# The first feed-forward product of a graph transformer layer as three products of rounded parts, one turn later in the pipeline

## The diff under test

The weights W1 are split once a layer on VectorE into a rounded part and the rest, and the transposed rows are split for each group: ScalarE makes the rounded part, VectorE the rest. The up product becomes three products of these parts on TensorE (rounded x rounded, rounded x rest, rest x rounded) in one accumulation. Up and down come one turn later in the feed pipeline, and the stage has a turn more. In layers 1 to 3 the keys stage takes five edge steps instead of four, the feed stage 14 instead of 15. The parts share memory with tiles of other stages. The helpers are there before the change, in use by the experts:

```diff
--- before.py
+++ after.py
@@ -513,9 +513,9 @@
         X, stats, ie = keep["X"], keep["stats"], keep["ie"]
 
 
-        (big, hL), (w1, w2, uT) = k.share(
+        (big, hL), (w1, w2, uT, w1_high, w1_rest) = k.share(
             [("big", [128, NT, D]), ("hL", [128, 2, KC, T2])],
-            [("w1", [128, KC, FF]), ("w2", [128, FC, D]), ("uT", [128, 2, FC, T2])])
+            [("w1", [128, KC, FF]), ("w2", [128, FC, D]), ("uT", [128, 2, FC, T2]), ("w1_high", [128, KC, FF]), ("w1_rest", [128, KC, FF])])
         kT_all = big[:].rearrange("p t d -> p (t d)")[:, 0:KC * N].rearrange("p (k n) -> p k n", k=KC)
         wq, wk, wv, wo = (k.sb(n, [128, KC, D]) for n in ("wq", "wk", "wv", "wo"))
         ln = k.sb("ln", [128, 4, KC])
@@ -528,8 +528,9 @@
         shifts = k.sb("shifts", [P, NT])
         xhat = k.sb("xhat", [P, 2, 2, D])
         hT = k.sb("hT", [128, 2, KC, T2])
-        kexp = k.sb("kexp", [128, 2, KC, T2])
-        kt = k.sb("kt", [P, 2, 2, D])
+        (kexp,), (hT_rest,) = k.share([("kexp", [128, 2, KC, T2])], [("hT_rest", [128, 2, KC, T2])])
+        (kt_whole,), (hT_high,) = k.share([("kt", [128, 2, 2, D])], [("hT_high", [128, 2, KC, T2])])
+        kt = kt_whole[0:P]
         vt = k.sb("vt", [P, 2, 2, D])
         kmaxs, ksums = k.sb("kmaxs", [128, KC, NG]), k.sb("ksums", [128, KC, NG])
         kmax, kbias = k.sb("kmax", [128, KC]), k.sb("kbias", [128, KC])
@@ -569,7 +570,8 @@
         up_in_psum, gelu_done = ([k.sem(f"{n}{f}") for f in range(FC // 2)] for n in ("up_in_psum", "gelu_done"))
         down_in_psum, down_taken = pair("down_in_psum"), pair("down_taken")
         bias_added = k.sem("bias_added")
-        wf_loaded = k.sem("wf_loaded")
+        wf_loaded, w_high_done, w_split = k.sem("wf_loaded"), k.sem("w_high_done"), k.sem("w_split")
+        h_high_done, h_split = pair("h_high_done"), pair("h_split")
 
         E = E_LOCAL * P
         NSTEP = E_LOCAL // STEP
@@ -599,10 +601,10 @@
         edge_done, gap_ready, p_ready, carry_taken, rows_done = (k.sem(n) for n in ("edge_done", "gap_ready", "p_ready", "carry_taken", "rows_done"))
 
         PHASES = ("keys", "values", "queries", "feed")
-        TURNS = {"keys": NG + 3, "values": NG, "queries": NG + 2, "feed": NG + 3}
+        TURNS = {"keys": NG + 3, "values": NG, "queries": NG + 2, "feed": NG + 4}
         AHEAD = {"keys": 1, "values": 0, "queries": 0, "feed": 1}
         REST = {"keys": 5, "values": 1, "queries": 1, "feed": 1}
-        SHARES = {"keys": 4, "values": 5, "queries": 3, "feed": 15}
+        SHARES = {"keys": 5, "values": 5, "queries": 3, "feed": 14}
         FIRST = {"queries": 4, "feed": NSTEP - (L - 1) * sum(SHARES.values()) - 4}
         HEAVY = STEP // 2
 
@@ -918,7 +920,16 @@
                     dve.wait_ge(xT_in_psum[b], seen((l + 1) * uses[b]))
                 give_shift()
                 dve.wait_ge(wb_loaded, seen((l + 1) * (16 * 4)))
-                written_out(l, NG, [(3, residual(6, down_in_psum, down_taken, b2, res2_done))], *edges(l, "feed"))
+                dve.wait_ge(wf_loaded, seen((l + 1) * 32))
+                split_high(dve, w1_high[:], w1[:]).then_inc(w_high_done, 1)
+                dve.wait_ge(w_high_done, seen(l + 1))
+                split_rest(dve, w1_rest[:], w1[:], w1_high[:]).then_inc(w_split, 1)
+
+                def split_h(g):
+                    dve.wait_ge(h_high_done[g.b], seen(g.m + 1))
+                    split_rest(dve, hT_rest[:, g.b], hT[:, g.b], hT_high[:, g.b]).then_inc(h_split[g.b], 1)
+
+                written_out(l, NG, [(2, split_h), (4, residual(6, down_in_psum, down_taken, b2, res2_done))], *edges(l, "feed"))
 
             dve.wait_ge(res2_done, seen(L * NG * 2))
 
@@ -1044,18 +1055,20 @@
                     last.then_inc(down_in_psum[g.b], 1)
 
                 def up(g):
-                    pe.wait_ge(h2T_ready[g.b], seen(g.m + 1))
+                    pe.wait_ge(h_split[g.b], seen(g.m + 1))
                     n = pe.snap(l * NG + g.i)
                     for f in range(FC):
                         if f % 2 == 0:
                             pe.wait_ge(gelu_done[f // 2], seen(n))
                         for kc in range(KC):
-                            last = pe.matmul(feat(ps[2 + f // 2])[:, f % 2, :], w1[:, kc, f * 128:(f + 1) * 128], hT[:, g.b, kc, :], start=(kc == 0), stop=(kc == KC - 1))
+                            lhs = [w[:, kc, f * 128:(f + 1) * 128] for w in (w1_high, w1_rest)]
+                            last = product_of_parts(pe, feat(ps[2 + f // 2])[:, f % 2, :], lhs, (hT_high[:, g.b, kc, :], hT_rest[:, g.b, kc, :]),
+                                                    kc == 0, kc == KC - 1)
                         if f % 2:
                             last.then_inc(up_in_psum[f // 2], 1)
 
-                pe.wait_ge(wf_loaded, seen((l + 1) * 32))
-                pipeline(pe, l, NG, [(0, x1_transposes), (1, up), (2, down)])
+                pe.wait_ge(w_split, seen(l + 1))
+                pipeline(pe, l, NG, [(0, x1_transposes), (2, up), (3, down)])
 
         @block.scalar
         def _(act):
@@ -1189,8 +1202,13 @@
                 all_of(down_in_psum, l)
 
                 def h2T_used(g):
+                    act.wait_ge(h_split[g.b], seen(g.m))
+
+                def h_high(g):
+                    act.wait_ge(h2T_ready[g.b], seen(g.m + 1))
                     if g.i >= 2:
                         act.wait_ge(up_in_psum[FC // 2 - 1], seen(l * NG + g.i - 1))
+                    act.activation(hT_high[:, g.b].bitcast(F32R), hT[:, g.b], ACT.Copy).then_inc(h_high_done[g.b], 1)
 
                 def gelu(g):
                     n = l * NG + g.i
@@ -1202,7 +1220,7 @@
                         last.then_inc(gelu_done[f], 1)
 
                 act.wait_ge(shift_ready, seen(2 * l + 2))
-                written_out(l, NG, [(0, norm(xhat2_ready, x1T_in_psum)), (1, take_hT(2, x1T_in_psum, h2T_used, h2T_ready)), (2, gelu)], *exps(l, "feed"))
+                written_out(l, NG, [(0, norm(xhat2_ready, x1T_in_psum)), (1, take_hT(2, x1T_in_psum, h2T_used, h2T_ready)), (1, h_high), (3, gelu)], *exps(l, "feed"))
             edge_store(NSTEP - 1)
             for b in range(RING):
                 act.wait_ge(got_stored[b], seen(32 * len(range(b, NSTEP, RING))))
```

## The program it belongs to

```
x = xn                                   # (6250, 256)
for i in range(4):
    h = layernorm(x, ln1_g[i], ln1_b[i])
    x = x + linear_attention(h, Wq[i], Wk[i], Wv[i], Wo[i], bo[i])   # softmax of q over channels, of k over nodes
    h = layernorm(x, ln2_g[i], ln2_b[i])
    x = x + (gelu(h @ W1[i] + b1[i]) @ W2[i] + b2[i])                # W1: 256 x 1024, W2: 1024 x 256
# beside it, over 200000 edges in order of destination:
e = leaky_relu(a_src[src] + a_dst[dst]); alpha = segment softmax of e over dst
out = segment_sum(xh[src] * alpha, dst)
```

## Baseline

| | |
|---|---|
| median of three runs | 4334.63 us |
| profiled execution, its own time | 4336.41 us, span 4334.7 us |
| busy in the span | TensorE 3152.7 us (73%), VectorE 3076.8 (71%), ScalarE 1560.2 (36%), GpSimd 2440.7 (56%) |
| layer 1's feed stage, 1420 to 1590 us | TensorE 170.00 of 170 us, VectorE 143.65, ScalarE 87.07, GpSimd 137.08, granted clock 1.00 |
| the same layer's start of feed | shifts made at 1399.33 us, first up product at 1406.14 us |
| start of the statistics behind it | 1773.10 us |
| keys stage of layer 1, exponentials of its edge steps | at 971.06, 1001.89, 1032.76 and 1062.97 us |
| in the experts, which already use parts | a rounding copy of 128x492 417 ns, a subtraction 665 ns; of 128x2048 1221 and 2284 ns |
| one residual of a group, from 1448.97 to the end of its statistics at 1451.17 us | 2.2 us |

### Profiler output for the unedited kernel

How to read it: one execution, slowest core, us unless ns; L and a number is a source line. 1 busy time by engine, 2 the same in 40 slices (tenths; PEclk the granted TensorE clock), 3 DMA queues, 4 the chain that set the end, 5 groups by cost and what they waited for, 6 DMA issues and landing times. The chain is left out here.

```text
span 4334.7 us, 52574 instructions
## 1 busy us (share of the span) xinstructions
PE 3152.7 (73%) x16064; PEld 2743.8 (63%) x16064; DVE 3076.8 (71%) x6519; ACT 1560.2 (36%) x3484; POOL 2440.7 (56%) x1882
## 2 busy tenths in 40 slices
PE   5493679976666999667679976666999236088990
PEld 4382568865554888556568865655888136088990
DVE  8433888786779888776988786779887386055547
ACT  3370134435422554343245435422554014022222
POOL 1357458886753788777458886752888350500006
PEclk8696889998888999778999987888999565599995
DMA  8433456667763666678446567763666740222214
GB/s 209 114 107 92 135 145 169 165 175 207 210 182 114 167 176 174 179 205 228 123 134 181 166 171 202 215 179 98 177 176 166 155 126 30 66 78 77 77 57 123
DMA packets 423110, 642.78 MB, mean 148 GB/s; under 512 B 217662, under 2 KB 350390, under 8 KB 409556
## 3 DMA queue, kind: packets, MB, share of 16 engines
q0 software_dynamic: 229152, 234.57, 21.1%
q10 hardware_dynamic: 67032, 251.55, 19.8%
q1 hardware_dynamic: 126768, 155.02, 12.8%
HBM read 347.66 MB, written 293.26 MB: 148 GB/s over the span
## 5 line engine op out<-in xcount | busy, mean ns | idle before, releaser
L709 POOL DMA_INDIRECT mix_got<-node_rows_dram,tok_ie x1600 | 2065.0, 1291 | 929.6 <-issue 479.1
L793 DVE SCALAR_TENSOR_TENSOR mix_got<-mix_got,mix_same_in 125x264 f32<-125x264 f32 x1500 | 748.5, 499 | 52.8
L1043 PE MATMUL mix_ps<-mix_w,mix_uT 128*125 128x256 f32 x3200 | 706.2, 379 | 0.0
L1053 PE MATMUL mix_ps<-mix_hT,mix_w 128*128 128x250 f32 x3200 | 703.0, 378 | 0.3 <-ACT mix_uT L1201 0.3
L1043 PEld LDWEIGHTS mix_ps<-mix_w,mix_uT 128*125 128x125 f32 x3200 | 600.3, 188 | 89.2
L1053 PEld LDWEIGHTS mix_ps<-mix_hT,mix_w 128*128 128x128 f32 x3200 | 606.8, 192 | 68.7 <-ACT mix_hT L1120 0.7
L777 DVE TENSOR_TENSOR mix_got<-mix_got 125x512 f32<-125x512 f32 x800 | 549.8, 687 | 125.0 <-ACT mix_got L1078 107.2
L1201 ACT ACTIVATE mix_uT<-mix_ps,mix_b 128x250 f32<-128x250 f32 x800 | 320.5, 472 | 208.2 <-PE mix_ps L1053 207.2
L1860 POOL DMA_INDIRECT coll_got<-ybuf_dram,held_slot x50 | 67.8, 1356 | 482.3 <-PEq L1837 467.4
L1120 ACT ACTIVATE mix_hT<-mix_ps,mix_ln 128x250 f32<-128x250 f32 x400 | 202.7, 565 | 275.3 <-PE mix_ps L938 198.3
L1108 ACT ACTIVATE mix_xhat<-x_X,mix_shifts,mix_rstd 125x256 f32<-125x256 f32 x400 | 219.9, 608 | 218.5 <-DVE mix_shifts L821 126.4
(11 more groups left out here) (334 smaller groups left out, 5648.1 us busy)
## 6 DMA issues: line engine op xcount, KB each, us to landing
edge_out_dram<-mix_got ACTq DMA_DIRECT2D x100, 1904.0 KB
mix_hL<-hT_dram SPq DMA_DIRECT2D x200, 250.0 KB, 3.6
mix_got<-node_rows_dram,tok_ie POOLq DMA_INDIRECT x1600, 4.3
hT_dram<-mix_hT SPq DMA_DIRECT2D x100, 250.0 KB
edge_out_dram<-mix_got ACTq DMA_DIRECT2D x100, 221.0 KB
exp_w<-in_L_ffn_w_dram ACTq DMA_DIRECT2D x16, 1024.0 KB
mix_w<-in_L_mix_W_dram ACTq DMA_DIRECT2D x8, 1024.0 KB, 9.2
exp_tok<-buf_dram SPq DMA_DIRECT2D x32, 246.0 KB
```

The source lines that it names most:

```text
L709: pool.indirect_dma_start(got[:, b, c, 0:D + HEADS], None, dram["node_rows"], bass.IndirectOffsetOnAxis(ap=ie[:, e:e + 1], axis=0)).then_i ...
L793: edge.link(dve.scalar_tensor_tensor(out=got[:, b, c, 0:D + HEADS], in0=past, scalar=same_in[:, s % 2, c:c + 1], in1=got[:, b, c, 0:D + HE ...
L1043: last = pe.matmul(tok(ps[6 + g.b])[:, t, :], uT[:, g.b, f, t * P:(t + 1) * P], w2[:, f, :], start=(f == 0), stop=(f == FC - 1))
L1053: last = pe.matmul(feat(ps[2 + f // 2])[:, f % 2, :], w1[:, kc, f * 128:(f + 1) * 128], hT[:, g.b, kc, :], start=(kc == 0), stop=(kc == KC ...
```

## A guess before measuring

It took feed turns, with TensorE and VectorE both near their limits, not to fall well under 13.2 us. Feed 13 us less and keys 11 more in three layers gave -6 us, gathers 4 less: 4325 us, range 4275 to 4375.

## Timing with the edit

Change in run time: +2.8%.

The changed kernel takes 4459.52 us (median of 4 runs, 4456.61 to 4468.33), the kernel before 4338.91 us beside it: a ratio of 1.028, 95% interval 1.0263 to 1.0296. That is 121 us slower. The profiled execution has a span of 4457.0 us, the one before 4334.7.

A forecast was written before the change was run, and what follows sets the result against it.

The forecast's parts named there:

- The step that failed: Feed stage, layers 1 to 3: 25 turns of at least 13.2 us plus 20 and 10, 360 us, 13 us less a layer.
- TensorE's 12.8 us: Feed turn on TensorE: 14.1 us a group before, less 1.3 us from the up product's 6.8 going to 5.5 us.
- VectorE's 340 us: Feed stage on VectorE: fifteen edge steps and 25 residuals, 340 us; a step less, subtractions and weight split more, unchanged.
- the 19 us of an edge step: VectorE in feed: eight multiplies, sixteen sums and some logits, about 19 us a step with its wait for ScalarE.
- The way to the slower side: Feed: edge work ahead of each split delays TensorE every turn, 13.8 us; keys' step 14 us; 4370 us; slower, chance 0.30.
- 14 us for the keys: Slower case, keys stages: the moved edge step costs 14 us instead of the main forecast's about 11 us a layer.
- 4 us less for the gathers: GpSimd's gathers: better balance of them after the step moves to the keys saves 4 us in the kernel.
- Layer 0 was called neutral: Layer 0's feed: keeps fifteen steps and so VectorE's and GpSimd's load, hence no gain there.
- The late start: Start of feed: first up product waits for the weights' split and two turns of edge work, some 20 us instead of 5.
- The product of parts: Feed's up product: 6.8 us to 5.5 us, 1.3 us a group, 32 us a layer if TensorE stayed the limit.
- The keys: Keys stages, layers 1 to 3: moved step costs about 11 us each: 6 stored features, 3 gap, 2 exponentials.

## Review

### Why the prediction was wrong

It said 4325 us, with 4275 to 4375, and about a third of a chance each for faster, the same and slower. Measured: 4459.5 us.

**The main cause.** The change put VectorE's subtraction for each group into TensorE's path, behind edge work that waits for ScalarE's exponentials, and ScalarE makes these only after a rounded copy and eight gelu instructions that wait for TensorE's last up product. VectorE takes the edge work of a turn in two slots, with the subtraction and the residual between them; an edge step makes its logits in one slot and its first multiply, the one that needs the exponentials, in the next. Where a step began in the second slot of a turn, its multiply stood, waiting, ahead of the next turn's subtraction. This closed a ring of the three engines and made the turn 18.3 us long instead of 12.95, six times in layer 1: some 32 us of a stage that grew by 24.2, as the product of parts took 29 off it and the later start put 20 on. With the subtraction alone put ahead of the turn's edge work the kernel took 4325.59 us instead of 4459.52; with the order kept and the 14 steps of layers 1 to 3 begun in first slots it took 4343.13 us, VectorE's wait for the exponentials in layer 1's feed falling from 40.2 to 0.7 us, and TensorE's six stalls going with it (of the 39 us that each feed stage of layers 1 and 2 lost there, about 6 are a shorter end of the stage). Both runs loosen the ring on VectorE. Its other links, on ScalarE, are read from the trace, and no run changed them alone.

**The step that failed** is the length of a feed turn: "A turn can't well fall under 13.2 us. I get 20 + 25 x 13.2 + 10 = 360 us". The 13.2 us come without a working. They lie between TensorE's 12.8 us (14.1 less 1.3) and the 13.6 that VectorE's 340 us make over 25 turns, and both of these are totals of work. As a floor the number was wrong, since most turns took 12.95 us; as a mean it was too low, since six took 18.3 and the mean is 14.2. The wait for ScalarE was in the 19 us of an edge step as a constant, from a kernel in which nothing of TensorE hung on it (14.9 us in the stage, free). It was not followed round: who releases ScalarE at that moment, and what stands behind the waiting multiply. Up to the start of the next statistics, as the forecast counts, feed in layer 1 took 398.0 us, not 360 (before: 373.8); with the subtraction put ahead of the edge work it took 363.5. The way to the slower side that the prediction named, edge work that delays TensorE in every turn (13.8 us a turn, 4370 us), had the right place, but a delay by work in every turn, where it was a wait in six. Its own terms (a feed of 375 us against 373, 14 us for the keys, 4 us less for the gathers) give 4379 us and not 4370.

**Layer 0 was called neutral**, since it keeps fifteen steps. It lost the most, 416.6 us against 379.1, by the same failed step. With 15 steps in 58 slots it is the steps two to eight that begin in second slots. The multiply of the first of these stands ahead of the stage's first subtraction, which puts the first up product at 31.6 us instead of layer 1's 26.9, and the other six make six stalls in the stage's first half, one with a wait of 7.06 us where the others have 3.5. With the subtraction moved ahead layer 0's feed takes 380.0 us, about the time before, as the prediction had it.

**The late start.** Forecast: first up product 20 us after the start of the stage instead of 5; measured 26.9 in layer 1 and 31.6 in layer 0, before 6.8. Part of it is no loss: with the subtraction ahead of the edge work and no edge work in the first two turns the first product came 15.1 us earlier than with the subtraction ahead alone, and the stage got only 5.0 us shorter.

**The product of parts.** Forecast 1.3 us a group and 32 us a layer; measured 1.15 us a turn, and 25 to 27 us a layer when the three products were exchanged for one in the kernel without stalls (4449.01 against 4325.59 us). That part held in the main.

**The keys.** Forecast 11 us a layer for the moved step; measured 6 in the changed kernel. The values stages behind them, which the forecast left out, took 1 to 4 us more each in the changed kernel. Moved alone in the kernel before, the step cost 21 us in all (4359.98 us). With the step put back in the changed kernel it took 4469.6 us, no less than with it moved: it is no cause of the loss. The 4 us forecast for a better balance of the gathers were not measured by any run.

That 4325 us was forecast and the kernel with the subtraction ahead of the edge work took 4325.59 is partly luck, since start, keys, values and product were each off by some microseconds and made up for one another. But it shows what was priced: the work, in an order that had no ring.

### What to carry to other kernels

When a step is put on an engine that works in written order, and another engine's next work hangs on it, look at what stands ahead of it in that queue and what that waits for, until the chain ends or comes back to where it began; compare the length of a ring with the work that runs beside it, not the engines' totals. A wait that costs nothing before a change can be its whole price afterwards. Steps spread by a fraction (here 58 slots for 14 steps, 4.14 each) drift between good and bad places: check the worst place, not the mean.

### What the runs showed of the hardware that was not expected

A wait of TensorE of 3.51 us cost more than itself: the turn was 5.3 us longer. The granted clock in the changed kernel around this stall of layer 1's feed, in windows of 4 and 2 us (busy time and count of PE, PEld, DVE, ACT, POOL, then the clock, the DMA's share and its GB/s):

```profile
1759.00:1763.00 4.00, 0.51 (x5) 0.27 (x3) 3.68 (x9) 0.10 (x1) 0.00 (x0) 1.00 0.83 219
1763.00:1765.00 2.00, 1.99 (x13) 1.99 (x14) 1.93 (x5) 0.91 (x2) 0.00 (x0) 0.76 0.27 98
1765.00:1767.00 2.00, 2.00 (x11) 2.00 (x11) 1.90 (x4) 0.00 (x0) 1.67 (x2) 0.50 0.00 0
1767.00:1769.00 2.00, 2.00 (x18) 2.00 (x17) 1.90 (x4) 0.00 (x0) 1.70 (x2) 0.89 0.28 65
```

The clock was still full in the wait and fell to 0.50 (1.2 GHz) a microsecond after work had begun again, and TensorE had stood still for 3.51 us before. The products then start 0.21 us apart instead of 0.12:

```profile
1763.47 0.28 PE L181 MATMUL mix_ps<-mix_hT_high,mix_w_high 128*128 128x250 f32 x1
1763.59 0.28 PE L181 MATMUL mix_ps<-mix_hT_rest,mix_w_high 128*128 128x250 f32 x1
...
1765.13 0.41 PE L181 MATMUL mix_ps<-mix_hT_rest,mix_w_high 128*128 128x250 f32 x1
1765.34 0.42 PE L181 MATMUL mix_ps<-mix_hT_high,mix_w_rest 128*128 128x250 f32 x1
```

That is another 1.6 us of the stall: 7.27 us for an up product instead of 5.65. The Trainium skill ("TensorE: Matmul & The Clock Gate", section "Wait — 56ns, not 53.3ns?") puts starts N / 1.2 GHz apart on the slow clock and N / 2.4 GHz + 2.5 ns on the full one, so 208 and 107 ns for 250 columns. The trace agrees within 3% on the slow clock (213 ns) and has some 8% more on the full one (115 to 116 ns for these products, each with its own weight load); the measurement decides.
